# Delta rule stage of a hybrid model: two homes for a batch's rows, and three operations moved within a turn

### What does this kernel compute?

```python
q = _causal_conv_silu(x @ Wq, conv_q_w)      # k and v likewise, with two steps (nh = 2) for each row
q = _l2norm(q) / np.float32(np.sqrt(Dh)); k = _l2norm(k)
beta = 2.0 * sigmoid(x @ Wb); g = -exp(A_log) * softplus(x @ Wa + dt_bias)
def step(state, inp):                         # 512 rows, one after the other
    q_t, k_t, v_t, b_t, g_t = inp
    state = state * exp(g_t)
    for j in range(nh):
        corr = einsum('bhk,bhkv->bhv', k_t[:, j], state)
        u = (v_t[:, j] - corr) * b_t[:, j]
        state = state + einsum('bhk,bhv->bhkv', k_t[:, j], u)
    return state, einsum('bhk,bhkv->bhv', q_t, state)
o = o * rsqrt(mean(o * o) + EPS) * norm_w * silu(x @ Wg)
out = o @ Wo
```

### Which lines change?

The parts `x_hi` and `x_lo` become two buffers each, taken in turn by even and odd batches. The load of the next batch's rows is issued in the first turn of a batch, not in the last. On VectorE the operation that makes the query's norm term (`qden`) goes from the end of the turn to a place behind the seventh state (S6). On ScalarE the copy of the last level goes ahead of the four squares of the output, and the copy of the second u ahead of the first tap of V0. The computation itself stays the same.

```diff
-        x_hi, x_lo = (sb(f"g_x_{i}", [P, KD, L], F32R) for i in ("hi", "lo"))
+        x_hi, x_lo = (some(2, f"g_x_{i}", [P, KD, L], F32R) for i in ("hi", "lo"))
...
-            def rows(b):
-                for i, piece in enumerate((x_hi, x_lo)):
+            def rows(b, j):
+                for i, piece in enumerate((x_hi[j], x_lo[j])):
...
-                if hp * QN + q == H - 1:
-                    sp.wait_ge(s["d_proj"], NB * u + NB + 1)
-                    rows(b + 1)
+                if hp * QN + q == 0:
+                    sp.wait_ge(s["d_proj"], NB * u + 1)
+                    rows(b + 1, 1 - j)
                 sp.wait_ge(s["d_wlo"], u + 2)
                 weights(hp * QN + q + 2)
...
-            def project(u, par, n, pieces=(0, 1)):
+            def project(u, par, n, j, pieces=(0, 1)):
-                terms = [(a[par], c, k) for k in range(KD) for a, c in ((w_hi, x_hi), (w_hi, x_lo), (w_lo, x_hi))]
+                terms = [(a[par], c[j], k) for k in range(KD) for a, c in ((w_hi, x_hi), (w_hi, x_lo), (w_lo, x_hi))]
...
+                jn = 1 - j if own and hp * QN + q == H - 1 else j
...
-                    project(u + 1, 1 - par, K0, (0,))
+                    project(u + 1, 1 - par, K0, jn, (0,))
...
@@ scalar, turn
                     silu(u, q, K0)
+                copy_u(u, 1)
+                if own:
                     first_tap(u, par, V0)
-                copy_u(u, 1)
-                if own:
                     act.wait_ge(s["d_proj"], NB * u + 1 + PROJ[GB] + 1)
...
+                if inverse:
+                    copy_last(u)
                 act.wait_ge(s["d_o"], u + 3)
                 for m in range(TT):
                     ins = A(osq[:, m, :], ob[:, m, :], ACT.Square, accum_out=oss[:, m:m + 1])
                 ins.then_inc(s["d_osq"], 1)
-                if inverse:
-                    copy_last(u)
...
@@ vector, turn
                 chain_R(u, q, 6)
                 chain_S(u, q, 6)
+                if own:
+                    dve.wait_ge(s["d_qsq"], u + 2)
+                    V.scalar_tensor_tensor(out=qden[q][:], in0=ssq[:], scalar=NORM_GUARD, in1=floor[:], op0=ALU.max, op1=ALU.mult)
                 chain_R(u, q, 7)
...
                 V.scalar_tensor_tensor(out=oT[:], in0=ob[:].rearrange("p m n -> p (m n)"), scalar=norm_w[:], in1=gate[(q + 2) % QN][:],
                                        op0=ALU.mult, op1=ALU.mult).then_inc(s["d_oT"], 1)
-                if own:
-                    dve.wait_ge(s["d_qsq"], u + 2)
-                    V.scalar_tensor_tensor(out=qden[q][:], in0=ssq[:], scalar=NORM_GUARD, in1=floor[:], op0=ALU.max, op1=ALU.mult)
```

More of the change, by code:

```diff
@@ L515, in units @@
                         for q in range(QN):
-                            turn(b * H + hp * QN + q, q, b * (H // 2) + hp * (QN // 2) + q // 2, b, hp)
+                            turn(b * H + hp * QN + q, q, b * (H // 2) + hp * (QN // 2) + q // 2, b, hp, j)
         @block.sync
@@ L539, in tap_rows, with turn @@
                 sp.dma_start(taps[par][:], io["taps"][h % H]).then_inc(s[f"d_w{par}"], 16)
-            def turn(u, q, pair, b, hp):
+            def turn(u, q, pair, b, hp, j):
                 par = q % 2
@@ L572, in _ @@
             tables(1, 1)
-            rows(0)
+            rows(0, 0)
             sp.wait_ge(s["d_wlo"], 1)
@@ L729, in chain_s, with turn @@
                     mm.then_inc(s["d_o"], 1)
-            def turn(u, q, pair, b, hp, own=True, inverse=True):
+            def turn(u, q, pair, b, hp, j, own=True, inverse=True):
                 par = q % 2
                 o = 1 - par
+                jn = 1 - j if own and hp * QN + q == H - 1 else j
                 made = u + 1 if inverse else u
@@ L749, in turn @@
                 if own or inverse:
-                    project(u, par, V0, (1,))
+                    project(u, par, V0, j, (1,))
                 chain_s(u, q, 0, made)
                 if own:
-                    project(u, par, GB, (0,))
+                    project(u, par, GB, j, (0,))
                 chain_ks(u, q, 1)
                 if own:
-                    project(u, par, GB, (1,))
+                    project(u, par, GB, j, (1,))
                 chain_u(u, par, 1)
@@ L759, in turn @@
                     pe.wait_ge(s["d_bv"], 2 * u + 2)
-                    project(u, par, QB, (0,))
+                    project(u, par, QB, j, (0,))
                 chain_s(u, q, 1, made)
                 if own:
-                    project(u, par, QB, (1,))
+                    project(u, par, QB, j, (1,))
                 chain_ks(u, q, 2)
@@ L780, in turn @@
                     pe.wait_ge(s["d_conv"], 5 * u + 4)
-                    project(u, par, V1, (0,))
+                    project(u, par, V1, j, (0,))
                 chain_s(u, q, 3, made)
                 if own:
-                    project(u, par, V1, (1,))
+                    project(u, par, V1, j, (1,))
                 chain_ks(u, q, 4)
@@ L826, in turn @@
                 if own:
-                    project(u + 1, 1 - par, K0, (1,))
+                    project(u + 1, 1 - par, K0, jn, (1,))
                     spread_start(u + 1)
@@ L845, in turn @@
                     pe.wait_ge(s["d_qsq"], u + 2)
-                    project(u + 1, 1 - par, K1, (0,))
+                    project(u + 1, 1 - par, K1, jn, (0,))
                 if inverse:
@@ L849, in turn @@
                 if own:
-                    project(u + 1, 1 - par, K1, (1,))
+                    project(u + 1, 1 - par, K1, jn, (1,))
                 if inverse:
@@ L854, in turn @@
                     pe.wait_ge(s["d_bv"], 2 * u + 3)
-                    project(u + 1, 1 - par, V0, (0,))
+                    project(u + 1, 1 - par, V0, jn, (0,))
                 pe.wait_ge(s["d_on"], u + 2)
@@ L872, in _ @@
             pe.wait_ge(s["d_at"], 1)
-            project(0, 0, K0)
-            project(0, 0, K1)
+            project(0, 0, K0, 0)
+            project(0, 0, K1, 0)
             pe.wait_ge(s["d_bv"], 1)
-            project(0, 0, V0, (0,))
+            project(0, 0, V0, 0, (0,))
             chain_u(0, 0, 0)
             units(pe, turn)
-            turn(UNITS, 0, None, None, None, own=False)
-            turn(UNITS + 1, 1, None, None, None, own=False, inverse=False)
+            turn(UNITS, 0, None, None, None, 0, own=False)
+            turn(UNITS + 1, 1, None, None, None, 0, own=False, inverse=False)
         @block.scalar
@@ L942, in squares, with turn @@
                 ins.then_inc(s["d_ksq"], 1)
-            def turn(u, q, pair=None, b=None, hp=None, own=True, inverse=True):
+            def turn(u, q, pair=None, b=None, hp=None, j=None, own=True, inverse=True):
                 par = q % 2
@@ L949, in turn @@
                     silu(u, q, K0)
-                    first_tap(u, par, V0)
                 copy_u(u, 1)
                 if own:
+                    first_tap(u, par, V0)
                     act.wait_ge(s["d_proj"], NB * u + 1 + PROJ[GB] + 1)
@@ L1086, in end_keys, with turn @@
                                 ALU.mult).then_inc(s["d_kend"], 1)
-            def turn(u, q, pair=None, b=None, hp=None, own=True, inverse=True, base=None):
+            def turn(u, q, pair=None, b=None, hp=None, j=None, own=True, inverse=True, base=None):
                 ch.turn(u * PER + PRE if base is None else base)
```

### Where does the old version spend its time?

The page is one execution under the profiler, slowest core; times in us unless marked ns, Lnnn a source line. Parts: engine busy times, 40 slices in busy tenths (PEclk is TensorE's granted clock), DMA queues, the critical chain, the costliest instruction groups (busy, mean ns, idle before and its releaser), DMA issues. The chain is left out here.

```text
span 4286.6 us, 108406 instructions
## 1 busy us (share of the span) xinstructions
PE 3863.0 (90%) x38395; PEld 3209.4 (75%) x38395; DVE 2863.8 (67%) x7247; ACT 2232.5 (52%) x6182; POOL 1584.5 (37%) x2837
## 2 busy tenths in 40 slices
PE   6698998999989989899898599799999999999989
PEld 5577777777777777777777588677787777777768
DVE  5577776777767767677776354377676676676555
ACT  2466666666656666566565244244444444444344
POOL 0566666666666666567665000000000000000010
PEclk9999999999999999999999599899999999999989
DMA  4333333333333333333333231201111111111021
GB/s 164 103 86 95 89 87 93 89 92 84 94 82 86 93 93 89 84 90 88 92 89 89 93 104 64 78 29 54 54 43 44 54 34 53 39 47 49 16 66 35
DMA packets 543245, 322.36 MB, mean 75 GB/s; under 512 B 251744, under 2 KB 501088, under 8 KB 541024
## 3 DMA queue, kind: packets, MB, share of 16 engines
q1 hardware_dynamic: 542688, 315.21, 25.4%
HBM read 231.00 MB, written 84.01 MB: 73 GB/s over the span
## 5 line engine op out<-in xcount | busy, mean ns | idle before, releaser
L1037 DVE SCALAR_TENSOR_TENSOR g_conv<-g_r,g_taps,g_conv 128x511 f32<-128x511 f32 (+2 forms) x961 | 713.0, 742 | 27.1 <-ACT g_conv L896 7.9
L2069 ACT ACTIVATE a_pr<-a_pr,a_low 128x128 f32<-128x128 f32 (+3 forms) x512 | 286.9, 561 | 394.6 <-DVE a_low L2214 378.3
L2369 POOL TENSOR_TENSOR a_dg<-a_const,a_fl 128x384 fp32r<-128x384 f32 x32 | 26.5, 828 | 1157.6 <-DVE a_fl L2221 1157.6
L604 PE MATMUL g_r<-g_x_hi,g_w_hi 128*128 128x512 f32 x646 | 325.1, 503 | 86.4 <-DMA g_x_lo<-xs_d 39.1
L2214 DVE CUSTOM_DVE_ANT_0 a_pr<-a_sc,a_bias 128x128 f32<-128x128 f32 (+3 forms) x512 | 242.2, 486 | 197.9 <-issue 178.8
L900 ACT ACTIVATE g_us<-g_chn 128x128 f32<-128x128 f32 x528 | 146.1, 277 | 334.6 <-PE g_chn L710 331.4
L1897 PE MATMUL a_out<-a_pt,a_v 128*128 128x512 f32 (+3 forms) x1024 | 297.2, 433 | 0.9 <-DVE a_oT L2234 0.9
L1065 DVE SCALAR_TENSOR_TENSOR g_R<-g_chn,g_ctab,g_bv 128x128 f32<-128x128 f32 x462 | 161.1, 349 | 180.3 <-PE g_chn L703 174.3
L1223 POOL TENSOR_TENSOR g_prod<-g_small 64x14 f32<-64x14 f32 (+6 forms) x896 | 228.6, 255 | 136.7 <-DMA g_small<-lower_d 71.3
L896 ACT ACTIVATE g_conv<-g_r,g_taps 128x512 f32<-128x512 f32 x322 | 221.2, 687 | 107.0 <-PE g_r L604 98.7
L1225 POOL TENSOR_TENSOR g_small<-g_small,g_prod 64x14 f32<-64x14 f32 (+6 forms) x896 | 242.4, 271 | 70.3
(11 more groups left out here) (378 smaller groups left out, 11762.9 us busy)
## 6 DMA issues: line engine op xcount, KB each, us to landing
g_w_raw<-w_heads SPq DMA_DIRECT2D x66, 768.0 KB, 4.4
lower_d<-g_L SPq DMA_DIRECT2D x64, 512.0 KB, 3.3
g_U<-upp_d SPq DMA_DIRECT2D x64, 512.0 KB, 5.0
a_w<-w_groups SPq DMA_DIRECT2D x32, 640.0 KB, 4.6
oT_d<-g_oT SPq DMA_DIRECT2D x67, 256.0 KB, 5.0
g_T<-low_d SPq DMA_DIRECT2D x64, 256.0 KB, 3.0
g_T<-low_d SPq DMA_DIRECT2D x128, 128.0 KB, 3.3
f_oT<-oT_d SPq DMA_DIRECT2D x8, 2048.0 KB, 8.3
```

What stands on the lines that cost most here:

```text
L604: mm = M.matmul(BANK[n], a[:, k, n, :], c[:, k, :], start=(i == 0), stop=(i == len(terms) - 1))
L1037: ins = V.scalar_tensor_tensor(out=y[:, k:L], in0=x[:, 0:L - k], scalar=tap, in1=y[:, k:L], op0=ALU.mult, op1=ALU.add)
L2069: A(pr[g % 2][:, i, 0:width(i)], pr[g % 2][:, i, 0:width(i)], ACT.Exp, scale=-1.0, bias=low[g % 2][:, i:i + 1], accum_out=tot[g % 2][:, i: ...
```

### How long did it take before?

| | |
|---|---|
| median of 3 runs | 4294.24 us (4283.04 to 4300.72) |
| profiled execution | 4288.36 us, span 4286.6 us |
| granted TensorE clock over the span | 0.959 |
| PE, PEld busy | 3863.0 us (90%), 3209.4 us (75%) |
| DVE busy | 2863.8 us (67%) |
| ACT busy | 2232.5 us (52%) |
| POOL busy | 1584.5 us (37%) |
| 400 to 2300 us (delta rule): PE, DVE, ACT, POOL busy | 1735.2, 1381.8, 1170.9, 1247.8 of 1900 us |

### Did it help?

| | before | after |
|---|---|---|
| median | 4297.48 us (4283.04 to 4301.36, 4 runs) | 4112.34 us (4109.43 to 4129.45, 4 runs) |
| profiled span | 4286.6 us | 4107.6 us |
| granted TensorE clock over the span | 0.959 | 0.970 |

The account below looks back on a forecast made before the run. TensorE was taken to set the time in the delta rule stage, so shortened waits count: 39 + 10 + 19 + 12 = 80 us, less some 6, gives 4294 - 74 = 4220 us, between 4178 and 4260.

Parts of the forecast that it names:

- TensorE's four waits: Delta rule stage: waits for the rows, last level's copy, first state and second u's copy; 80 us expected from all four.
- query norm operation: VectorE, ahead of the first state: moving it saves 0.3 us a turn, 19 us of TensorE's 55.0 us wait.
- rows' load: Next batch's rows: with two homes all 8 TensorE waits, about 5 us each, go; 39 us.
- last level's copy: ScalarE, ahead of the squares: 10 us of a 36.2 us wait gained, the rest becoming waits for the scaled output.
- second u's copy: ScalarE, ahead of a tap of 0.69 us: removes most of TensorE's 15.3 us wait, 12 us.
- deduction of 6 us: Taken off the 80 us sum: some 6 us that other waits take back.
- way to a slower kernel: Later squares delay scaled output, store and next unit's first u over 1.3 us in 64 turns: 85 us, about 4305; slower 0.03.
- ends of the range: Low 4178 us: the norm operation's whole 1 us goes, 55 us instead of 19; high 4260 us: only the rows' wait saved.

### Why the sum was far too small

The kernel went from 4297 to 4112 us, 185 us by the medians, 4.2% by the ratio. The prediction was 4220 us, with 4178 as its low end. It read the length of TensorE's four waits rightly and mis-sized what every one of them was worth.

- **The query norm operation was mis-sized most: 19 us expected, 70 measured.** The main causes of the outcome are this operation and the rows' load, in about equal parts. The prediction saw 1.30 us for 128x4 elements in one turn and held most of that for a cost of the turn's boundary, which would stay. That step failed. It was a wait for GpSimd: 49 of 64 such operations took over 0.35 us, and all 49 ended where a GpSimd operation ended. With the operation put back at the end of the turn the kernel took 4182.2 us; at that place with one operand taken out of PSUM it took 152 ns in the median, never over 155, and the kernel 4124.6 us. VectorE stood still for up to 4.5 us in front of the first state, and TensorE waited 55.0 us for that state. Behind the seventh state GpSimd is in short steps of 0.2 to 0.3 us, and the operation took 0.16 us. The Trainium skill, "SBUF — State Buffer", section "Who interferes with whom", says that a VectorE instruction with two SBUF inputs contends with a GpSimd instruction that reads SBUF, as the second input goes through the interface they share, and that the later one is blocked until the other ends. The traces agree on the inputs; here the blocked operation even let three of GpSimd's pass (3.28 us).

- **The rows' load: 39 us expected, 71 measured** with one home put back into the changed kernel (4183.6 us), and 57 us (interval 34 to 77) for the two homes alone in the kernel before. The waits were 39.1 us as read. The step that failed was to price a wait at its length alone and leave out the clock behind it: TensorE had idled 5.1 us and then ran 4 us at a granted clock of 0.50, 1.2 GHz. With all 8 waits TensorE worked 38 us at the low clock, half of it lost: 39 + 19 = 58 us, which agrees with the 57. The 13 us from there to 71 are not explained, and the intervals do not resolve them. The Trainium skill, "TensorE: Matmul & The Clock Gate", section "Part 1: The HAM clock gate (the "warmup" mystery)", has the same two levels, 2.4 GHz when busy and 1.2 GHz after idling; this trace agrees.

- **The last level's copy: 10 us expected, 27 measured** (4139.7 us with the copy behind the squares again). The exchange was of the right kind: putting the copy back returned 36.3 us of waits for it and took away 14.4 us of waits for the scaled output. The step that failed is its size: the prediction gave up 26 us to it, 0.4 us in every turn. In most turns the delay just fitted into the slack, and TensorE waited only 17 times. Ahead of 15 of these waits the norm term of the output, another 128x4 operation with both inputs in SBUF, had taken 0.46 to 4.2 us instead of 0.16, and had ended each time where a GpSimd operation ended. The moved copy used up the slack that had hidden such stretches.

- **The second u's copy: 12 us expected, 2 measured**, which is no difference, and TensorE's idle time stayed the same to 0.2 us. The matmuls' wait of 15.3 us was there, but with the other moves made it is 4.9 us whether the copy comes before the tap or after it; with the norm operation late and the copy early it is 4.9 us too. The prediction priced it as a wait of its own. It needed a second delay beside the late copy; whether that was the late first state or the late copy of the last level was not separated.

- **The deduction of 6 us for waits that come back elsewhere** had the right kind. The one that grew is the scaled output's, by 15 us.

- **The way to a slower kernel** asked for a scaled output over 1.3 us later in each turn. TensorE waited 20.3 us for it in total, in 17 waits.

- **The ends of the range** do not quite follow from their own terms. The norm operation's 55 us instead of 19 gives 4184 us and not 4178, and the rows' wait alone 4255 and not 4260. The outcome lies well outside either way.

The parts taken back singly cost 71 + 70 + 27 + 2 = 170 of the 185 us. By the ratios to the kernel before, run again beside them, they cost 72, 76, 31 and 5 us, 184 against 179 for the whole. Each is uncertain by some 25 us, an estimate from the intervals of the ratios, so what the parts do together is not resolved.

By the traces, 128 of the 179 us of span are idle time of TensorE and 51 us are the same matmuls at a better clock. The prediction's sum had waits alone in it and nothing for the clock. But the idle part alone is also well over the 74 us forecast, mostly by the norm operation and the last level's copy. The clock's part is the less certain one: with the second u's copy put back, TensorE's idle time was the same and its busy time 22 us longer.

### To carry to other kernels

An instruction that takes many times what its shape asks for (1.3 us for 128x4) is waiting inside its own bar: look at what the other engines do at its end before calling it overhead. A VectorE operation with both inputs in SBUF belongs where GpSimd is idle or in short steps, or should have one input in PSUM. Price a stall of TensorE of some microseconds at its length plus half of the time that it then works at the low clock. A short wait may need two delays at once, so the sum of the waits is not the sum of what the moves are worth. A move that uses up slack lays open whatever the slack had hidden.

### What did the runs show of the hardware?

- A VectorE operation of 128x4 elements with both inputs in SBUF took 152 ns to 4.8 us beside GpSimd's operations, and in half of the long cases did not get its turn between two that followed closely on each other. With one input in PSUM it took 150 to 155 ns at the same place. A 128x512 operation with one input in PSUM and one in SBUF took 750 to 752 ns beside the same neighbours.
- The norm term of the output (both inputs in SBUF too) took 4.23 us once in the kernel after, where the longest wait for the scaled output is 4.0 us. All 15 of its durations over 0.35 us end with a GpSimd operation, as the query's did. No run moved it or gave it an input in PSUM, so what that would be worth is not shown.
